# A ViT layer with a grouped expert FFN on one core: only the chosen groups' experts, ranked together, tokens picked by matmuls with 0/1 rows

## The chip, the cores and the metric

The kernel runs on one core of a Trainium2 chip. Its time is the device time of one execution in microseconds. Five engines work side by side, each through its own list of instructions in a fixed order, and wait for each other by semaphores: PE (matmul), DVE (vector), ACT (scalar), POOL (GpSimd) and SP, which here only issues DMAs.

## What is computed

Eight images of 128 x 128 pixels become 512 tokens (8 x 64) of 128 features: a gated patch embedding, one attention layer with rotary positions, and then the FFN, a mixture of 32 experts in 4 groups of 8. Only the FFN is touched here:

```python
x = inp.reshape(-1, d)                              # 512 tokens
gw = _topk_gate(x @ wg_group, GK, G)                # 2 of 4 groups per token, softmax of the two
z = _layernorm(x, ln_g, ln_b)
out = jnp.zeros_like(x)
for g in range(G):
    iw = _topk_gate(z @ wg_inner[g], EK, E)         # 2 of 8 experts per token in each group
    moe = jnp.zeros_like(z)
    for e in range(E):
        h = jax.nn.relu(z @ W1[g, e] + b1[g, e])
        moe = moe + iw[:, e:e + 1] * (h @ W2[g, e] + b2[g, e])
    y = _layernorm(z + moe, gln_g[g], gln_b[g])
    out = out + gw[:, g:g + 1] * y
return out.reshape(b, t, d) + inp
```

`gw` is zero for two of the four groups of every token, so their `y` does not count. Each expert is 128 -> 512 -> 128.

## The kernel before

The FFN runs as 32 units, one an expert (`SEQUENCE`). `up` (L519) multiplies the four 128-column chunks of `W1` by the unit's tokens. `W1` is split into two f16 halves (`w_hi` by ACT in `split_hi`, `w_lo` by DVE in `split_lo`), the tokens too, so a chunk takes three f16 matmuls (L538 to L540) into one PSUM bank. ACT, and for the last chunk of a sparse unit DVE, apply the bias and relu (L694, L1030). `down` (L542) is four f32 matmuls against `W2` (L549), which the trace counts as eight passes. ACT adds the bias (`take_output`, L701), PE turns the result back to tokens by rows (`turn_output`, L561), and DVE takes it (`take_turned`, L1032): into `y_tok` for DRAM, or, in a dense unit, at once with its gate into `mixed[g]`.

How wide a unit is: in each group the 8 experts are ranked by their token count. The expert of rank r in a group has at most 1024 / (r + 1) tokens, so its unit has the fixed capacity 512, 512, 342, 256, 204, 170, 146 or 128. Ranks 0 and 1 are dense: they take all 512 tokens. The first two units of the program are two fixed experts, also dense, so that there is work while the ranks are found. In all 10 units of 512 columns and 22 sparse ones, 9830 columns.

How a sparse unit gets its tokens: DVE computes for each token and group two rows in a DRAM table (`slot`). POOL scatters the tokens there (`scatter_tokens`, 32 indirect DMAs, L761), SP loads the rows of one unit back transposed (`load_tokens`, L362). Both tables were cleared by SP beforehand. A sparse unit's output goes to a second DRAM table (`store_output`, L371) and comes back by indirect gathers (`gather_outputs`, L771, 8 a group). `add_routed`, `normalize` and `add_output` on DVE finish a group; three groups in the course of the units (`ADD_AT`, `NORM_AT`, `OUT_AT`), the fourth at the end.

What sets the order: everything is written out by hand. In step n PE does `up(n, 0)`, `down(n-1, 0)`, `up(n, 1)`, the other downs of n-1, `up(n, 2)`, `up(n, 3)` and the turn of unit n-1 (or, where unit n is under 256 columns, the turn of n-1 one step later). ACT does two relus of n, the output of n-1, the other relus and `split_hi(n + 2)`. DVE does the relu of n, the taking of n-1 or n-2 and `split_lo(n + 2)`. SP keeps ten experts' weights in flight (`WRING`).

The lines between which the order of one step is set, on PE:

```python
for c in range(2):
    up(n, c); down(n - 1, c)          # (guards left out)
    if c == 0 and n >= 2 and not turned_soon(n - 1):
        turn_output(n - 2)
for c in (2, 3):
    down(n - 1, c)
up(n, 2); up(n, 3)
if n >= 1 and turned_soon(n):
    turn_output(n - 1)
```

## Time and profile before

| | us |
|---|---|
| median of 3 runs (196.62 to 198.3) | 197.75 |
| the profiled execution | 198.12 |
| its span, first to last instruction | 196.3 |
| PE busy | 170.8 (87%) |
| DVE busy | 121.5 (62%) |
| ACT busy | 104.2 (53%) |
| POOL busy | 71.5 (36%) |

Mean granted clock of PE: 0.964. In the span, 41.6 MB are moved by DMA.

How to read it: a busy share is a mean over stages with different limits. A matmul's duration holds the way through the pipeline, so two matmuls in a row overlap in the trace; what one costs in a stream is the distance from start to start. The same holds on DVE and ACT in part: an operation that waits for nothing starts before the one ahead of it has ended. Where several equal instructions are merged, the row gives their common length and the count.

### The profile page before, as it was taken

What the parts mean: (1) busy time and instruction counts of PE and PEld (TensorE: products, weight loads), DVE (VectorE), ACT (ScalarE), POOL (GpSimd) and SP (SyncE); (2) the same over time, 40 slices, a digit from 0 to 9 for tenths busy, and PEclk for the clock granted to TensorE, in tenths of its full rate; (3) what the DMA queues carried; (4) which work ended last, traced back from release to release, by engine and by line L of the source; (5) the groups of instructions that cost most, each with busy time, mean ns of one, the idle gap of its engine ahead of it and who ended that gap; (6) DMA issues with size and microseconds to landing.
All of it is one profiled execution on the core that took longest, in us unless ns stands there. A gap on an engine that the chain in (4) does not pass through costs nothing.

```text
span 196.3 us, 3447 instructions
## 1 busy us (share of the span) xinstructions
PE 170.8 (87%) x1035; PEld 110.4 (56%) x1035; DVE 121.5 (62%) x375; ACT 104.2 (53%) x220; POOL 71.5 (36%) x78
## 2 busy tenths in 40 slices
PE   6886968999988929995999998999999989999910
PEld 2642557764434414684779854479978964544400
DVE  1788795579993680444153621987679872446794
ACT  4332447337438422574556785466876866654410
POOL 6032200000078777777401771760000673770000
PEclk9999999999999997999699999999999999999975
DMA  5999999960099975569839999599589232110001
GB/s 174 388 347 425 420 414 393 395 228 5 3 272 391 415 240 152 174 182 231 270 64 280 275 353 251 162 205 248 155 245 313 59 98 82 40 53 13 0 2 53
DMA packets 29938, 41.56 MB, mean 212 GB/s; under 512 B 12896, under 2 KB 22624, under 8 KB 29920
## 3 DMA queue, kind: packets, MB, share of 16 engines
q1 hardware_dynamic: 27872, 37.15, 58.1%
q0 software_dynamic: 2048, 4.20, 7.9%
q8 instruction: 8, 0.13, 0.3%
q14 instruction: 10, 0.08, 0.1%
HBM read 21.82 MB, written 17.04 MB: 198 GB/s over the span
## 4 chain that ended last, share of the span: by engine, by line
PE 57%; DVE 16%; DMA 14%; issue 4%; POOL 4%; SPq 1%; ACT 1%; DVEq 0%; POOLq 0%
PE bank L549 25%; DMA z_slots<-z_rows 8%; PE bank L538 7%; PE bank L539 6%; PE bank L540 6%; PE bank L561 4%; POOL z_rows L761 4%; DMA mid<-mid_in 4%; DMA z_rows<-z_pair,slot 3%; PE bank L428 2%; DVE gate_in_inner L1061 1%; DVE gate_in_inner L1051 1%; PE bank L468 1%; PE bank L434 1%; PE bank L458 1%
## 5 line engine op out<-in xcount | busy, mean ns | idle before, releaser
L549 PE MATMUL bank<-probs_both,w_stage 128*128 128x512 f32 (+6 forms) x256 | 79.6, 435 | 0.3 <-DVE probs_both L1030 0.3
L694 ACT ACTIVATE probs_both<-bank,w_stage 128x512 f32<-128x512 f32 (+6 forms) x106 | 54.6, 532 | 19.3 <-PE bank L540 18.9
L549 PEld LDWEIGHTS bank<-probs_both,w_stage 128*128 128x128 f32 x256 | 43.9, 196 | 16.1 <-issue 10.5
L761 POOL DMA_INDIRECT z_rows<-z_pair,slot x32 | 32.3, 1010 | 39.6 <-DVE slot L1006 30.1
L701 ACT ACTIVATE y_T<-bank,w_stage 128x512 f32<-128x512 f32 (+6 forms) x32 | 16.5, 517 | 33.4 <-PE bank L549 33.2
L538 PE MATMUL bank<-z_slots,w_hi 128*128 128x342 f16 (+5 forms) x88 | 22.6, 263 | 6.4 <-DMA z_slots<-z_rows 6.4
L1030 DVE TENSOR_SCALAR probs_both<-bank,w_stage 128x342 f32<-128x342 f32 (+5 forms) x22 | 9.7, 441 | 27.1 <-PE bank L540 20.4
L904 DVE TENSOR_TENSOR w_lo<-w_stage,w_hi 128x512 f16<-128x512 f32 x32 | 22.0, 690 | 5.2 <-ACT w_hi L640 4.2
L539 PE MATMUL bank<-z_slots,w_hi 128*128 128x342 f16 (+5 forms) x88 | 22.6, 263 | 0.0
L540 PE MATMUL bank<-z_slots,w_lo 128*128 128x342 f16 (+5 forms) x88 | 22.5, 263 | 0.0
L640 ACT ACTIVATE w_hi<-w_stage 128x512 f16<-128x512 f32 x32 | 19.9, 626 | 3.9 <-DMA w_stage<-experts_in 3.9
L771 POOL DMA_INDIRECT qkT<-y_rows,slot x8 | 8.4, 1045 | 24.1 <-DMA y_rows<-y_tok 21.9
L538 PE MATMUL bank<-z_all,w_hi 128*128 128x512 f16 x40 | 15.1, 379 | 1.5 <-DVE w_lo L904 1.5
L561 PE MATMUL bank<-mid,y_T 128*128 128x128 f32 x85 | 15.0, 278 | 0.8 <-ACT y_T L701 0.8
L540 PE MATMUL bank<-z_all,w_lo 128*128 128x512 f16 x40 | 15.2, 379 | 0.0
L539 PE MATMUL bank<-z_all,w_hi 128*128 128x512 f16 x40 | 15.2, 379 | 0.0
L399 PE MATMUL bank<-warm 128*128 128x512 f16 x50 | 13.2, 417 | 1.5 <-POOLq L739 1.5
L538 PEld LDWEIGHTS bank<-z_slots,w_hi 128*128 128x128 f16 x88 | 8.8, 100 | 9.7 <-DMA z_slots<-z_rows 7.1
L561 PEld LDWEIGHTS bank<-mid,y_T 128*128 128x128 f32 x85 | 10.4, 141 | 5.4 <-ACT y_T L701 3.7
L771 POOL DMA_INDIRECT rot_a<-y_rows,slot x8 | 8.4, 1055 | 13.0 <-issue 13.0
L1041 DVE COPY y_tok<-bank 128x256 f32<-128x256 f32 (+2 forms) x22 | 9.1, 423 | 4.4 <-PE bank L561 4.2
L539 PEld LDWEIGHTS bank<-z_slots,w_hi 128*128 128x128 f16 x88 | 8.8, 100 | 5.4 <-issue 3.2
(185 smaller groups left out, 205.2 us busy)
## 6 DMA issues: line engine op xcount, KB each, us to landing
w_stage<-experts_in SPq DMA_DIRECT2D x32, 516.0 KB, 5.2
z_rows<-z_slots SPq DMA_DIRECT2D x4, 1536.0 KB, 18.0
y_rows<-z_slots SPq DMA_DIRECT2D x4, 512.0 KB, 7.5
y_rows<-z_slots SPq DMA_DIRECT2D x15, 128.0 KB, 5.9
y_rows<-y_tok SPq DMA_DIRECT2D x15, 128.0 KB, 3.8
mid<-mid_in SPq DMA_DIRECT2D x1, 964.0 KB, 7.3
y_rows<-y_tok SPq DMA_DIRECT2D x4, 192.0 KB, 4.3
ffn<-ffn_in SPq DMA_DIRECT2D x1, 631.0 KB, 8.3
```

Source lines behind the costliest of these rows:

```text
L399: nc.tensor.matmul(bank[spare][:], warm[:, 0:P], warm[:], start=True, stop=True)
L538: nc.tensor.matmul(o, w1_hi[:, n % SPLITS, cols], z_hi, start=True, stop=False)
L539: nc.tensor.matmul(o, w1_hi[:, n % SPLITS, cols], z_lo, start=False, stop=False)
L540: nc.tensor.matmul(o, w1_lo[:, n % SPLITS, cols], z_hi, start=False, stop=True).then_inc(up_done, 1)
L549: nc.tensor.matmul(bank[4 + n % 2][:, 0:CAP[r]], w2, hid[:, n % 2, c, 0:CAP[r]], start=(c == 0), stop=(c == HC - 1)).then_inc(down_done, 1)
L561: mm = nc.tensor.transpose(bank[6 + (n + 1) % 2][:, t * D:(t + 1) * D], y_T[:, n % 2, t * P:(t + 1) * P], ident)
L640: nc.scalar.activation(w1_hi[:, n % SPLITS, :], w_stage[:, n % WRING, W_AT:W_AT + H], ACT.Copy).then_inc(w1_hi_ready, 1)
L694: nc.scalar.activation(hid[:, n % 2, c, 0:cap], bank[c][:, 0:cap], ACT.Relu, bias=w_stage[:, n % WRING, c:c + 1]).then_inc(h_act, 1)
L701: nc.scalar.activation(y_T[:, n % 2, 0:cap], bank[4 + n % 2][:, 0:cap], ACT.Identity, bias=w_stage[:, n % WRING, B2_AT:B2_AT + 1]).then_in ...
L761: nc.gpsimd.indirect_dma_start(z_rows[g][:, :], bass.IndirectOffsetOnAxis(ap=slot[:, i:i + 1], axis=0), z_pair[:, c, :], None).then_inc(z_ ...
L771: nc.gpsimd.indirect_dma_start(y_pick[g][:, pick * NC + c, :], None, y_rows[g][:, :], bass.IndirectOffsetOnAxis(ap=slot[:, i:i + 1], axis= ...
L904: nc.vector.tensor_tensor(w1_lo[:, n % SPLITS, :], w_stage[:, n % WRING, W_AT:W_AT + H], w1_hi[:, n % SPLITS, :], ALU.subtract).then_inc(w ...
```

## The change

*Groups.* Of each token only the two groups with a nonzero gate count. A token then has four experts instead of eight. The token's two groups are called sets (i = 0, 1): `mixed`, `y_pick`, `y_gain` and the normalization run over two sets instead of four groups, and each set's group norm weights are fetched for each token from a DRAM table (`gather_norms`, 8 indirect DMAs).

*Ranks.* The 30 experts other than the two fixed ones are ranked together. With 2048 places in all, rank r has at most 2048 / (r + 1) tokens; ranks 0 to 4 are dense. Capacities of the 25 sparse units: 342, 292, 256, 228, 204, 186, 170, 158, 146, 136, 128 (wide) and 120, 114, 108, 102, 98, 94, 90, 86, 82, 78, 76, 74, 70, 68 (narrow).

*Order.* Two fixed units, three narrow ones (68, 70, 74), then eleven pairs of a wide and a narrow one, from 342 with 76 to 128 with 120, then the five dense units. Wide units have all four relus on ACT, narrow ones the last on DVE.

*Tokens.* The scatters, the transposing loads and the cleared token table are gone. DVE makes 0/1 rows (`select`: four operations, one a chunk of 128 tokens, `iota == place`), PE multiplies the tokens by them (`pick_z`: eight f16 matmuls into banks 6 and 7), DVE copies the result out (`move_z`). Sparse outputs still go through DRAM, now in one table with one gather stage after the last sparse unit (16 indirect DMAs).

*Ranking.* It is done in 32 partitions by 32 columns, with small matmuls to turn and spread the ranks (`turn_local`, `order_local`, `spread_ranks`).

```diff
-CAP = [min(N, -(-(TOP * N // (r + 1)) // 2) * 2) for r in range(RANKS)]
-DENSE = 2
+RANKED = G * E - FIXED
+DENSE = 5
+CAP = [N] * DENSE + [-(-(TOP * TOP * N // (r + 1)) // 2) * 2 for r in range(DENSE, RANKED)] + [N] * FIXED
...
+NARROW = [r for r in SPARSE if CAP[r] < P]
+WIDE = [r for r in SPARSE if CAP[r] >= P]
+SEQUENCE = ([RANKED + i for i in range(FIXED)] + NARROW[:-4:-1]
+            + [r for pair in zip(WIDE, NARROW[-4::-1]) for r in pair] + list(range(DENSE)))
+STORED = FIXED + len(SPARSE)
+ZRING, SELRING = 3, 3
...
-    return RELU_ACT if is_routed(n) else range(HC)
+    return RELU_ACT if is_sparse(n) and CAP[unit(n)] < P else range(HC)
...
-            def load_tokens(g, r):
-                sync.wait_ge(z_scattered[g], 16 * TOP * NC)
-                sync.dma_start_transpose(z_slots[:, g % 2, :, LOAD_AT[r]:LOAD_AT[r] + LOAD[r]],
-                                         z_rows[g][r * N:r * N + LOAD[r], :]).then_inc(z_landed[g % 2][r], 16)
...
+            def pick_z(n):
+                k, cap = n - FIXED, CAP[unit(n)]
+                if k == 0:
+                    pe.wait_ge(spread_ready, 1)
+                pe.wait_ge(sel_ready, k + 1)
+                reuse(pe, z_moved, k if two_banks(n) or two_banks(n - 1) else k - 1)
+                for part in range(2):
+                    o = bank[6 + part][:, 0:cap] if two_banks(n) else bank[6 + n % 2][:, part * cap:(part + 1) * cap]
+                    for c in range(NC):
+                        mm = nc.tensor.matmul(o, z_pair[:, c, part * D:(part + 1) * D], sel[:, k % SELRING, c, 0:cap], start=(c == 0), stop=(c == NC - 1))
+                mm.then_inc(z_picked_mm, 1)
...
                 if c == 0:
-                    reuse(pe, y_T_ready, n - 1)
+                    reuse(pe, y_tok_ready, n - 1)
...
+                if n == FIXED:
+                    spread_ranks()
+                    pick_z(n)
+                    pick_z(n + 1)
...
+                if n >= FIXED and is_sparse(n + 2):
+                    pick_z(n + 2)
...
+            def select(n):
+                k, r, cap = n - FIXED, unit(n), CAP[unit(n)]
+                reuse(dve, z_picked_mm, k - SELRING + 1)
+                for c in range(NC):
+                    ins = nc.vector.tensor_scalar(sel[:, k % SELRING, c, 0:cap], iota16[:, 0:cap], local_ranked[:, c, r:r + 1], None, ALU.is_equal)
+                ins.then_inc(sel_ready, 1)
+
+            def move_z(n):
+                dve.wait_ge(z_picked_mm, n - FIXED + 1)
+                if n - ZRING >= FIXED:
+                    dve.wait_ge(up_done, (n - ZRING + 1) * HC)
+                ...
+                    nc.vector.tensor_copy(z_slots[:, n % ZRING, :, 0:cap], bank[6 + n % 2][:, 0:2 * cap].rearrange("p (t x) -> p t x", t=2)).then_inc(z_moved, 1)
...
             for n in range(UNITS_OUT + 1):
+                if n >= FIXED and is_sparse(n + 1):
+                    move_z(n + 1)
                 for c in range(HC):
                     if n < UNITS_OUT and c not in on_act(n):
                         relu(n, c)
...
+                if n >= FIXED and is_sparse(n + SELRING):
+                    select(n + SELRING)
+                if n == 3:
+                    softmax_gates()
+                    find_groups()
+                if n == 5:
+                    find_places()
+                if n == 7:
+                    find_slots()
...
+                if n == UNITS_OUT - 1:
+                    add_picked(0)
+            normalize()
+            add_output()
```

The rows below are the instructions of one engine in program order; "[waits ...]" names the semaphores, xN counts equal ones. The first place is DVE in the middle of the sparse units. Before, three sparse units of 170, 146 and 128 columns (L1030 relu, L1041 output, L904 the w_lo split):

```order
L1030 TENSOR_SCALAR probs_both<-bank,w_stage 128x170 [waits down_done,up_done]
L1041 COPY y_tok<-bank 128x256 [waits y_turned]
L904 TENSOR_TENSOR w_lo<-w_stage,w_hi 128x512 [waits up_done,w1_hi_ready]
L1030 TENSOR_SCALAR probs_both<-bank,w_stage 128x146 [waits down_done,up_done]
L1041 COPY y_tok<-bank 128x256 [waits y_turned]
L904 TENSOR_TENSOR w_lo<-w_stage,w_hi 128x512 [waits up_done,w1_hi_ready]
L1030 TENSOR_SCALAR probs_both<-bank,w_stage 128x128 [waits down_done,up_done]
L1041 COPY y_tok<-bank 128x256 [waits y_turned]
L904 TENSOR_TENSOR w_lo<-w_stage,w_hi 128x512 [waits up_done,w1_hi_ready]
```

After, two units, the wide one of 170 and the narrow one of 98 columns (L1146 `move_z`, L1162 output, L937 the split, L1133 `select`, L1153 relu):

```order
L1146 CAST z_slots<-bank 128x2x98 [waits up_done,z_picked_mm]
L1162 COPY k_heads<-bank 128x256 [waits y_stored7,y_turned]
L937 TENSOR_TENSOR w_lo<-w_stage,w_hi 128x512 [waits up_done,w1_hi_ready]
L1133 TENSOR_SCALAR sel<-iota,local_ranked 128x102 [waits z_picked_mm]
L1133 TENSOR_SCALAR sel<-iota,local_ranked 128x102 x3
L1146 CAST z_slots<-bank 128x2x158 [waits up_done,z_picked_mm]
L1153 TENSOR_SCALAR probs_both<-bank,w_stage 128x98 [waits down_done,up_done]
L1162 COPY y_tok_own<-bank 128x128 [waits y_stored0,y_turned]
L937 TENSOR_TENSOR w_lo<-w_stage,w_hi 128x512 [waits up_done,w1_hi_ready]
L1133 TENSOR_SCALAR sel<-iota,local_ranked 128x146 [waits z_picked_mm]
L1133 TENSOR_SCALAR sel<-iota,local_ranked 128x146 x3
```

Three operations a unit have become seven in a wide and eight in a narrow unit, and the move of the next unit stands ahead of the relu of this one.

The second place is PE between the dense units at the start and the first sparse one. Before, the first sparse unit (342) follows the last two ups and the turn of a dense one and waits for its landing:

```order
L538 MATMUL bank<-z_all,w_hi 128x512 [waits h_act]
L539 MATMUL bank<-z_all,w_hi 128x512
L540 MATMUL bank<-z_all,w_lo 128x512
L561 MATMUL bank<-mid,y_T 128x128 [waits y_tok_ready,y_T_ready]
L561 MATMUL bank<-mid,y_T 128x128 x3
L538 MATMUL bank<-z_slots,w_hi 128x342 [waits w1_lo_ready,h_act,w1_hi_ready,z_landed0_2]
L539 MATMUL bank<-z_slots,w_hi 128x342
```

After, the first sparse unit (68) comes behind the second fixed one (L528 `order_local`, L585 a turn, L579 down, L535 `spread_ranks`, L547 `pick_z`, L568 up):

```order
L528 MATMUL bank<-by_rank,localT 128x32 [waits by_rank_ready,localT_ready]
L528 MATMUL bank<-by_rank,localT 128x32 x3
L585 MATMUL bank<-mid,v_heads 128x128 [waits y_T_ready]
L585 MATMUL bank<-mid,v_heads 128x128 x3
L579 MATMUL bank<-probs_both,w_stage 128x512 [waits h_act] x4
L535 MATMUL bank<-diagonals,ones_rows 128x64 [waits ranked_ready,diagonals_ready]
L547 MATMUL bank<-sel,z_pair 128x68 [waits sel_ready,spread_ready]
L547 MATMUL bank<-sel,z_pair 128x68 x7
L547 MATMUL bank<-sel,z_pair 128x70 [waits sel_ready]
L547 MATMUL bank<-sel,z_pair 128x70 x7
L568 MATMUL bank<-z_slots,w_hi 128x68 [waits w1_lo_ready,h_act,w1_hi_ready,z_moved]
```

The wait for a DMA has become waits for DVE's `spread_ready`, `sel_ready` and `z_moved`; two dense units have left this place.

The third place is the end of DVE's list. Before, behind the last unit's turn (L1061 gathered rows, L1051 the last dense output, then the fourth group's normalization):

```order
L1061 SCALAR_TENSOR_TENSOR gate_in_inner<-shifted,top,gate_in_inner 128x128 [waits y_gathered3,dve_chain]
L1061 SCALAR_TENSOR_TENSOR gate_in_inner<-shifted,top,gate_in_inner 128x128 x3
L1061 SCALAR_TENSOR_TENSOR gate_in_inner<-shifted,top,gate_in_inner 128x128 [waits dve_chain]
L1061 SCALAR_TENSOR_TENSOR gate_in_inner<-shifted,top,gate_in_inner 128x128 x3
L1051 SCALAR_TENSOR_TENSOR gate_in_inner<-bank,gate_rank,gate_in_inner 128x128 [waits y_turned,y_added]
L1051 SCALAR_TENSOR_TENSOR gate_in_inner<-bank,gate_rank,gate_in_inner 128x128 x3
L1071 BN_STATS y_stats<-gate_in_inner 128x6 [waits y_tok_ready]
L1071 BN_STATS y_stats<-gate_in_inner 128x6 x3
L1074 BN_AGGR y_mv<-y_stats 128x2 [waits dve_chain]
```

After (L1178 gathered rows of both sets, L1168 the last dense output for both, then both normalizations):

```order
L1178 SCALAR_TENSOR_TENSOR gate_n<-rot_a,pick_gate,gate_n 128x128 [waits y_gathered0,y_tok_ready]
L1178 SCALAR_TENSOR_TENSOR gate_n<-rot_a,pick_gate,gate_n 128x128 x3
L1178 SCALAR_TENSOR_TENSOR gate_n<-rot_a,pick_gate,gate_n 128x128 [waits dve_chain]
L1178 SCALAR_TENSOR_TENSOR gate_n<-rot_a,pick_gate,gate_n 128x128 x3
L1178 SCALAR_TENSOR_TENSOR gate_in<-rot_b,pick_gate,gate_in 128x128 [waits y_gathered1,dve_chain]
L1178 SCALAR_TENSOR_TENSOR gate_in<-rot_b,pick_gate,gate_in 128x128 x3
L1178 SCALAR_TENSOR_TENSOR gate_in<-rot_b,pick_gate,gate_in 128x128 [waits dve_chain]
L1178 SCALAR_TENSOR_TENSOR gate_in<-rot_b,pick_gate,gate_in 128x128 x3
L1168 SCALAR_TENSOR_TENSOR gate_n<-bank,dense_gate,gate_n 128x128 [waits y_turned,dve_chain]
L1168 SCALAR_TENSOR_TENSOR gate_n<-bank,dense_gate,gate_n 128x128 x3
L1168 SCALAR_TENSOR_TENSOR gate_in<-bank,dense_gate,gate_in 128x128 x4
L1186 BN_STATS y_stats<-gate_n 128x6 [waits y_tok_ready]
```

Sixteen operations with gathered rows and eight with the last output stand here instead of eight and four, and the normalization has two sets of rows.

## Rows read from the trace of the kernel before

**Rows 1.** Windows: stretch, length, busy us by engine, granted clock, DMA.
```profile
73.00:76.40 3.40, 3.40 (x9) 1.64 (x10) 0.55 (x3) 0.55 (x1) 2.49 (x4) 0.50 0.55 135
...
113.40:163.90 50.50, 49.37 (x326) 36.12 (x325) 34.04 (x105) 34.70 (x81) 19.40 (x20) 1.00 0.76 205
...
187.55:196.30 8.75, 0.00 (x0) 0.00 (x0) 6.16 (x28) 0.50 (x2) 0.00 (x0) 0.59 0.11 31
```

**Rows 2.** The chain that ended last, 54 to 73 us: start, us, what.
```profile
54.53 1.16 POOL z_rows L761
...
64.58 5.40 DMA z_rows<-z_pair,slot
...
70.06 2.89 DMA z_slots<-z_rows
```

**Rows 3.** Timeline of PE, 64 to 69 us: start, us, line, op, shape, count.
```profile
64.88 2.74 PE L549 MATMUL bank<-probs_both,w_stage 128*128 128x512 f32 x6
...
67.45 0.38 PE L538 MATMUL bank<-z_all,w_hi 128*128 128x512 f16 x1
...
68.75 0.60 PE L561 MATMUL bank<-mid,y_T 128*128 128x128 f32 x4
```

**Rows 4.** Timeline of PE, around 111 us, units of 128 and 512 columns.
```profile
110.75 0.22 PE L538 MATMUL bank<-z_slots,w_hi 128*128 128x128 f16 x1
...
111.09 0.38 PE L538 MATMUL bank<-z_all,w_hi 128*128 128x512 f16 x1
```

**Rows 5.** Timeline of PE, 43 to 50 us, matmuls with few columns.
```profile
43.47 1.03 PE L499 MATMUL bank<-ffn,zhatT 128*128 128x4 f32 x8
...
44.36 0.63 PE L502 MATMUL bank<-mid,zT 128*128 128x128 f32 x4
...
49.55 0.25 PE L516 MATMUL bank<-picks,warm 128*128 128x32 f16 x4
```

**Rows 6.** Groups by line and shape: count, busy us, mean ns, idle before.
```profile
L904 DVE TENSOR_TENSOR w_lo<-w_stage,w_hi 128x512 f16<-128x512 f32 x32 | 22.0, 690 | 5.2 <-ACT w_hi L640 4.2
...
L1041 DVE COPY y_tok<-bank 128x256 f32<-128x256 f32 x15 | 6.1, 414 | 0.0
...
L1030 DVE TENSOR_SCALAR probs_both<-bank,w_stage 128x342 f32<-128x342 f32 x4 | 2.3, 575 | 13.5 <-PE bank L540 6.9 <-issue 6.6
...
L1030 DVE TENSOR_SCALAR probs_both<-bank,w_stage 128x128 f32<-128x128 f32 x3 | 1.1, 351 | 0.9 <-PE bank L540 0.9
...
L694 ACT ACTIVATE probs_both<-bank,w_stage 128x204 f32<-128x204 f32 x12 | 5.1, 428 | 1.2 <-PE bank L540 1.1
...
L640 ACT ACTIVATE w_hi<-w_stage 128x512 f16<-128x512 f32 x32 | 19.9, 626 | 3.9 <-DMA w_stage<-experts_in 3.9
...
L538 PEld LDWEIGHTS bank<-z_slots,w_hi 128*128 128x128 f16 x88 | 8.8, 100 | 9.7 <-DMA z_slots<-z_rows 7.1 <-issue 0.7 <-ACT probs_both L694 0.5
```

**Rows 7.** Timeline of DVE, 185 to 193 us, the tail.
```profile
185.91 2.31 DVE L1061 SCALAR_TENSOR_TENSOR gate_in_inner<-shifted,top,gate_in_inner 128x128 f32<-128x128 f32 x8
...
189.42 0.87 DVE L1071 BATCH_NORM_STATS2 y_stats<-gate_in_inner 128x6 f32<-128x128 f32 x4
...
190.33 0.38 DVE L1074 BATCH_NORM_AGGREGATE y_mv<-y_stats 128x2 f32<-128x6 f32 x4
...
192.12 0.16 DVE L1095 SCALAR_TENSOR_TENSOR y_small<-y_small 128x4 f32<-128x4 f32 x1
```

**Rows 8.** Timeline of DVE, 40 to 42 us, one-source operation from SBUF.
```profile
40.68 1.12 DVE L941 TENSOR_SCALAR zhat<-h,mv,small 128x128 f32<-128x128 f32 x4
```

**Rows 9.** Timeline of PE, 158 to 160 us; in brackets the idle time.
```profile
158.20 0.52 PE L549 MATMUL bank<-probs_both,w_stage 128*128 128x146 f32 x2 [0.26 <-DVE probs_both L1030]
...
159.33 0.38 PE L538 MATMUL bank<-z_all,w_hi 128*128 128x512 f16 x1 [0.28 <-DVE w_lo L904]
```

**Rows 10.** Gathers by line; DMA issues (count, KB, us to landing).
```profile
L771 POOL DMA_INDIRECT shifted<-y_rows,slot x8 | 7.7, 958 | 4.9 <-DMA y_rows<-y_tok 2.7 <-issue 2.1
...
y_rows<-y_tok SPq DMA_DIRECT2D x15, 128.0 KB, 3.8
```

547 lines of the change are left out of this document (308 added, 239 removed).

## The prediction

> **What bounds the kernel now.** I read the busy time by stages first. From 113.4 to 163.9 us PE is busy for 49.4 of 50.5 us, far above the other engines: in the expert units nothing else ends last [rows 1]. Between 73.0 and 76.4 us the same work ran at a granted clock of 0.50, that is 1.2 GHz, after PE had stood idle; after PE's last instruction 8.75 us are left, with DVE busy for 6.2 of them [rows 1]. The chain of waits shows why PE stood idle before 73 us: POOL scatters the tokens row by row (the first indirect DMA at 54.5 us), the last lands 5.4 us after 64.6, and the transposing load takes 2.9 us more [rows 2]. So there are three things to price: PE's work, the way to the first sparse unit, and the tail on DVE.
>
> **PE's price for a column.** In the timeline of PE, six f32 passes over 512 columns lie between 64.88 and 67.45 us, 0.428 us each, and six f16 matmuls of 512 between 67.45 and 68.75, 0.216 us each; the four transposes behind them stand 0.11 apart [rows 3]. At 128 columns six f16 matmuls take 110.75 to 111.09 us, 0.056 each: the price is proportional to columns [rows 4]. It is not so for f32: eight passes over 4 columns lie between 43.47 and 44.36 us, 0.111 each, which is what 132 columns cost; f16 has no such floor there, four matmuls of 32 columns take 0.25 us together, hardly more than one alone [rows 5]. A unit of c columns has 12 f16 matmuls up, 4 f32 matmuls (8 passes) down and one transpose a tile; a 512-wide unit is 12 x 0.216 + 8 x 0.428 + 0.44 = 6.46 us.
>
> **The change, step by step.**
> *Columns.* Before: 32 units with 9830 columns in all (10 of 512). After, by the new capacities: seven units of 512, eleven wide ones of 342 down to 128 (2246 columns, 23 tiles), fourteen narrow ones of 120 down to 68 (1260 columns): 7090. Each sparse unit gains eight f16 matmuls that pick its tokens.
> - Wide: 20 f16 matmuls and 8 f32 passes are 15.1 ns a column: 2246 x 15.1 = 33.9, and 23 x 0.11 = 2.5: 36.4 us.
> - Narrow: 20 x 0.42 = 8.4 ns a column, 10.6 us; the down passes stand at their floor, 14 x 8 x 0.112 = 12.5; turns 1.5: 24.6 us.
> Together 61 us for 25 sparse units.
>
> *To the first sparse unit.* Everything up to 44.8 us, where the return of z ends [rows 5], stays. Removed: 32 scatters, 22 transposing loads, clears of 10 MB. What was hidden behind them was two dense units; those now come last. PE now runs the two fixed units (2 x 6.46, less the last turn: 12.5), four transposes (0.44), four f32 matmuls of 32 columns and one of 64 at the floor of two passes each (1.1), 14.1 us; then come four hand-overs with DVE (the counts, the rank copies, the first 0/1 rows, the first move), some 0.7 us each with a short operation inside: 2.8. The first sparse unit starts at 44.8 + 16.9 = 61.7 us instead of 73.0. The experts' numbers now come out of eight operations of 32 columns instead of six of 256, one operation later, so SP asks for the weights at about the same time as now; its queue has the clears and the transposing loads no longer.
>
> *The new work on DVE.* A sparse unit costs four selections and one move (a copy of 2c columns out of PSUM). No row shows f16 in and out. Bounds: from above the PSUM form, 351 ns at 128 columns, 575 at 342; the other operations of DVE stand there too, 690 ns for the w_lo split, 414 for a two-tile copy [rows 6]. From below nothing under what bn_aggr costs, four in 0.38 us [rows 7]. Nearest is the f32 form from SBUF, four in 1.12 us, 0.26 apart, with two scalars a partition [rows 8]; with one scalar and half the bytes I take 0.15 (narrow) and 0.20 (wide). Groups of four: 0.6 and 0.8 us. The Trainium skill (VectorE: DVE Perf Modes, the perf-mode tier table) has 16-bit SBUF operands run four elements a cycle; by its formula, an estimate, four narrow selections would take 0.34 us and the sum below would fall by some 3.5 us. No row of this trace shows that mode.
>
> *The ring of waits.* PE would need 3.28 us for a wide unit (204) and 1.8 for a narrow one, 5.05 for the pair. But DVE works strictly in its order, and the pair is a ring: end of up in the wide unit, relu (0.43) and w_hi (0.63) on ACT, which with overlap end 1.15 later; w_lo split 0.69; four selections 0.6; the move of the next wide unit 0.55; a relu of the narrow unit 0.3; the copy of an older output 0.25: 3.5 us until PE may start the next wide unit and its first down [rows 6]; then PE still has 1.9 us of that unit. That is 5.4 us; every unit adds a wait of about the size that narrow units show now, 0.26 and 0.28 us [rows 9], of which I count 0.13 a unit as new. So 0.6 us a pair over PE's work: 11 x 0.6 = 6.6.
> - The first three narrow units are too short to hide DVE (two outputs of 512 to copy, splits, the 342 selection): 3 us.
> - Softmax, group and slot numbers are put between units 3 and 7 on DVE: 2 us of their 4 come through.
> - PE is half idle around 62 to 66 us; one stretch at 1.2 GHz as at 73 us costs at most 1.7 [rows 1]; I take 1.2.
> Sparse stage: 61 + 6.6 + 3 + 2 + 1.2 = 73.8 us, to 135.5.
>
> *Five dense units last.* 2.6 (the first one's up) + 4 x 6.46 + 3.43 (last down) + 1.6 (the output through ACT and its turn) = 33.5. DVE's eight operations for each take 2.3 of 6.46 us. Last turn at 169.0.
>
> *Tail.* Now: eight additions 2.31 us, four bn_stats 0.87, four bn_aggr 0.38, small steps of 0.2 [rows 7]. Two sets are now normalized at once at the end: take, bn_stats, bn_aggr, gain, output double: 1.1 + 0.8 + 0.3 + 1.05 + 1.15 = 4.4. Also DVE has 2.3 (unit 30) + 2 x 2.3 (gathered rows) ahead of the last unit and is 1.4 us later than now. 8.75 + 5.8 = 14.5 us. The return of outputs costs nothing as long as the dense stage covers it: the last sparse output leaves about 4 us into it, 3.8 us to land, 16 gathers of 0.96 + 0.3 us (20.2), some 2.5 to land: 30.5, and DVE asks at 34 [rows 10]. Without that cover all 16 gathers, some 22 us, would be in the open. The eight gathers of norm rows run on POOL, which then has nothing else, and are needed 60 us later.
>
> **The sum.** 44.8 + 16.9 + 73.8 + 33.5 + 14.5 = 183.5 us of span, against 196.3. The profiled execution took 198.12 us, 1.8 over its span and 0.4 over the median of 197.75. So **185 us**, 6.5% faster.
>
> **The rivals.**
> - *No ring:* DVE and ACT stay ahead, PE's work alone counts: 185 - 6.6 - 1.2 = 177. For it: PE is 98% busy now with three engines in such a ring [rows 1]. Against it: that DVE had two operations a unit beside relu, now it has seven. Chance 0.14.
> - *Selections at the PSUM price:* 0.25 and 0.35 apart instead of 0.15 and 0.20; only the narrow group lies on the ring, 0.4 x 14 = 5.6: 191. Chance 0.13.
> - *The clock falls more often:* narrow units end in waits, and four stretches at 1.2 GHz instead of one cost 5 more: 190. Against it: now the clock fell only behind idle PE, and stayed at 1.00 from 113 us on, through the units of 146 and 128 columns [rows 1]. Chance 0.06.
> - *Narrow f16 matmuls wait for their weights.* A load of 128 weight columns takes 0.10 us [rows 6], and at 128 moving columns the matmuls stand 0.056 apart [rows 4]. If they stand no closer with fewer, a narrow unit costs 20 x 0.018 = 0.36 more, 5 in all: 190. Halfway to the whole load, at 0.08, it would be 20 x 0.042 x 14 = 12: 197, no change. The four matmuls of [rows 5] speak against both. Chance 0.05. The Trainium skill (TensorE: Matmul & The Clock Gate, back-to-back issue gap) gives 81 ns for each pair of load and matmul at 128 columns as a sustained rate, which would be that 197; the trace shows 56.
> - *Slower: lockstep.* DVE's queue puts the move of unit n+1 and the relu of unit n in one line, and PE waits for both. If each of the two waits costs a full hand-over of 0.27 with the operation in front of it (0.35 to 0.55) in the open, a unit loses 0.75 us more than I count: 25 x 0.75 = 19, 204 us. It decides from 0.5 us a unit on (12.6 / 25). Against it: moves are written one unit ahead, selections three. Chance 0.06.
>
> **How the numbers follow.** Forecast, 180 to 189: 0.56. The range must take in 177 and 191 and the edges of their terms: 176.5 to 195 leaves out the lockstep, the 197, and what lies under PE's own work. Faster by over 1% (a measurement of this kernel tells about 1% from no change): forecast, no ring, PSUM price, clock, and the 190 among the f16 rivals, 0.90. Within 1%: 0.04. Slower: 0.06.
>
> **What would show it.** Right: first sparse matmul at about 61 to 62 us, no indirect DMA before it; wide-narrow pairs of 7 us at 342 falling to under 5; dense units 6.46 apart; about 14 us behind the last turn. Selections 0.15 to 0.2 apart tell the DVE price. Wrong would be: PE idle over 0.5 us before every unit, released by the move or the copy (lockstep); granted clock under 1.00 after 70 us; DVE waiting for the gathered rows.

## The result and the profile after

The changed kernel takes **185.32 us** (median of 4 runs, 183.96 to 187.68) against 198.03 for the kernel before on the same chip: a ratio of 0.934, 95% interval 0.925 to 0.943, which leaves out the slow execution of 187.68. Forecast were 185 us and a range of 176.5 to 195. The profiled execution took 186.48 us, with a span of 184.6.

| stage (by start and end in the trace) | forecast | measured |
|---|---|---|
| start to the first sparse up | 61.7 | 62.74 |
| sparse units, to the first dense up at 135.57 | 73.8 | 72.83 |
| five dense units, to the end of the last turn (169.47 + 4 x 0.11 = 169.9) | 33.5 | 34.3 |
| behind the last turn | 14.5 | 14.7 |
| span | 183.5 | 184.6 |

Windows of the changed kernel. Columns as in [rows 1]: stretch, length, busy us (and instructions) of PE, its weight loads, DVE, ACT and POOL, granted clock, share of the DMA engines, GB/s.

```profile
64.25:71.05 6.80, 6.50 (x44) 5.37 (x45) 4.81 (x19) 2.32 (x7) 0.00 (x0) 0.51 0.96 364
73.11:135.57 62.46, 60.41 (x639) 53.81 (x636) 46.39 (x165) 44.64 (x122) 7.32 (x8) 1.00 0.70 219
135.57:169.96 34.39, 33.61 (x130) 16.86 (x130) 23.50 (x83) 18.94 (x31) 15.54 (x16) 1.00 0.13 37
169.96:184.60 14.64, 0.17 (x2) 0.00 (x0) 11.96 (x54) 0.51 (x2) 0.00 (x0) 0.62 0.06 18
```

PE is busy for 60.4 of 62.46 us in the eleven pairs, at a clock of 1.00. Ahead of them stands a stretch of 6.8 us at 0.51 in the window, 1.2 GHz; in [rows 1] it was 3.4. DVE is busy for 46.4 of the pairs' 62.46 us, 74%, far from full, and yet the chain of waits runs through it (start, us, engine, what):

```profile
63.80 0.70 DVE sel L1133 x4
...
114.33 0.71 DVE sel L1133 x4
...
119.59 0.72 DVE sel L1133 x4
```

Where POOL's scatters and the transposing load stood at this point [rows 2], the selections stand now, once in every late pair (after these at 124.82 and 130.03), and at the start in front of the third narrow unit. From 165.4 us on this chain is DVE alone. The timeline of PE shows the first of these waits, and how closely narrow f16 matmuls follow each other:

```profile
62.74 0.20 PE L568 MATMUL bank<-z_slots,w_hi 128*128 128x68 f16 x1
...
63.10 0.19 PE L570 MATMUL bank<-z_slots,w_lo 128*128 128x68 f16 x1
...
64.55 0.67 PE L547 MATMUL bank<-sel,z_pair 128*128 128x74 f16 x8 [1.25 <-DVE sel L1133]
```

The twelve matmuls of the 68-column unit stand 0.033 us apart (11 steps in 0.36 us), each with a weight load of its own; the price by columns is 68 x 0.42 ns = 0.029. Then PE waits 1.25 us for the 74-column selection.

The two weight loads behind a matmul, from the groups by line and shape (count, busy us, mean ns, idle before), next to that of [rows 6]:

```profile
L579 PEld LDWEIGHTS bank<-probs_both,w_stage 128*128 128x128 f32 x256 | 39.8, 195 | 11.9 <-issue 7.7 <-DVE k_heads L1162 0.9 <-DVE y_tok_own L1162 0.7
...
L568 PEld LDWEIGHTS bank<-z_slots,w_hi 128*128 128x128 f16 x100 | 10.5, 105 | 1.9 <-DVE z_slots L1146 1.2
```

An f32 load takes about twice an f16 load, 0.195 against 0.105 us. DVE in one late pair, a narrow unit of 108 columns between two wide ones:

```profile
124.21 0.69 DVE L937 TENSOR_TENSOR w_lo<-w_stage,w_hi 128x512 f16<-128x512 f32 x1 [1.03 <-ACT w_hi L675]
124.82 0.72 DVE L1133 TENSOR_SCALAR sel<-iota,local_ranked 128x114 f16<-128x114 f16 x4
125.46 0.43 DVE L1146 CAST z_slots<-bank 128x272 f16<-128x272 f32 x1
125.81 0.32 DVE L1153 TENSOR_SCALAR probs_both<-bank,w_stage 128x108 f32<-128x108 f32 x1
126.05 0.28 DVE L1162 COPY k_heads<-bank 128x128 f32<-128x128 f32 x1
```

DVE waits 1.03 us for `w_hi`, splits, selects, moves, does the relu, copies; PE meanwhile:

```profile
122.95 0.64 PE L547 MATMUL bank<-sel,z_pair 128*128 128x136 f16 x8
...
124.13 0.97 PE L579 MATMUL bank<-probs_both,w_stage 128*128 128x146 f32 x6
124.94 0.21 PE L568 MATMUL bank<-z_slots,w_hi 128*128 128x108 f16 x1
...
125.60 0.57 PE L547 MATMUL bank<-sel,z_pair 128*128 128x114 f16 x8 [0.21 <-DVE sel L1133]
...
126.13 0.22 PE L570 MATMUL bank<-z_slots,w_lo 128*128 128x136 f16 x1
126.38 0.36 PE L579 MATMUL bank<-probs_both,w_stage 128*128 128x108 f32 x1
```

It picks when the selection is done (125.60): the four selections that end at 125.54 hold it. In front of the last row the queue of DVE shows up a second time: the first down of the narrow unit starts at 126.38, 0.25 us behind the matmul ahead of it where 0.06 is the spacing, as soon as DVE's copy (126.05 + 0.28) is done. Such a wait is shorter than a matmul's modelled length and so has no bracket; it is seen from start to start.

The tail, as in [rows 7]:

```profile
166.41 1.12 DVE L1168 SCALAR_TENSOR_TENSOR gate_in<-bank,dense_gate,gate_in 128x128 f32<-128x128 f32 x4
167.56 2.31 DVE L1178 SCALAR_TENSOR_TENSOR gate_n<-rot_a,pick_gate,gate_n 128x128 f32<-128x128 f32 x8
169.91 2.31 DVE L1178 SCALAR_TENSOR_TENSOR gate_in<-rot_b,pick_gate,gate_in 128x128 f32<-128x128 f32 x8
172.26 1.13 DVE L1168 SCALAR_TENSOR_TENSOR gate_n<-bank,dense_gate,gate_n 128x128 f32<-128x128 f32 x4
```

The take of unit 30 ends at 167.5, the gathered rows of both sets follow (2.31 us each), and only at 172.26 the take of the last unit, although its turn is done at 169.9.

### The profile page after: what moved, and what is told of

It reads as the page before. It is cut to its first block, busy times and chain, and to the rows that moved or that the text cites. A ratio compares the mean times of both kernels' runs of the same rounds, so it can differ in the third digit from the quotient of the medians.

```text
span 184.6 us, 3848 instructions
## 1 busy us (share of the span) xinstructions
PE 156.9 (85%) x1233; PEld 110.4 (60%) x1233; DVE 131.0 (71%) x464; ACT 96.9 (52%) x224; POOL 29.4 (16%) x39
## 4 chain that ended last, share of the span: by engine, by line
PE 61%; DVE 25%; issue 5%; DMA 4%; ACT 3%; SPq 1%; DVEq 0%; ACTq 0%
PE bank L579 24%; PE bank L568 6%; PE bank L547 5%; PE bank L569 5%; PE bank L570 5%; DMA mid<-mid_in 4%; PE bank L585 4%; DVE sel L1133 3%; PE bank L421 2%; DVE w_lo L937 2%; DVE gate_n L1168 1%; DVE gate_in L1168 1%; DVE gate_n L1178 1%; DVE gate_in L1178 1%; PE bank L461 1%
## 5 line engine op out<-in xcount | busy, mean ns | idle before, releaser
L579 PE MATMUL bank<-probs_both,w_stage 128*128 128x512 f32 (+25 forms) x256 | 64.6, 378 | 0.2
L729 ACT ACTIVATE probs_both<-bank,w_stage 128x512 f32<-128x512 f32 (+25 forms) x114 | 49.9, 458 | 19.4 <-PE bank L570 18.8
L579 PEld LDWEIGHTS bank<-probs_both,w_stage 128*128 128x128 f32 x256 | 39.8, 195 | 11.9 <-issue 7.7
L937 DVE TENSOR_TENSOR w_lo<-w_stage,w_hi 128x512 f16<-128x512 f32 x32 | 22.0, 689 | 12.5 <-ACT w_hi L675 12.3
L736 ACT ACTIVATE v_heads<-bank,w_stage 128x512 f32<-128x512 f32 (+25 forms) x32 | 14.3, 446 | 22.7 <-PE bank L579 22.5
L568 PE MATMUL bank<-z_slots,w_hi 128*128 128x68 f16 (+24 forms) x100 | 21.2, 228 | 0.9 <-DVE z_slots L1146 0.8
L569 PE MATMUL bank<-z_slots,w_hi 128*128 128x68 f16 (+24 forms) x100 | 21.2, 228 | 0.0
L570 PE MATMUL bank<-z_slots,w_lo 128*128 128x68 f16 (+24 forms) x100 | 21.0, 226 | 0.0
L547 PE MATMUL bank<-sel,z_pair 128*128 128x68 f16 (+24 forms) x200 | 17.6, 234 | 2.9 <-DVE sel L1133 1.8
L1133 DVE TENSOR_SCALAR sel<-iota,local_ranked 128x68 f16<-128x68 f16 (+24 forms) x100 | 19.1, 257 | 0.1
L547 PEld LDWEIGHTS bank<-sel,z_pair 128*128 128x128 f16 x200 | 12.7, 100 | 5.5 <-DVE sel L1133 2.7
L585 PE MATMUL bank<-mid,v_heads 128*128 128x128 f32 x65 | 12.9, 283 | 0.8 <-ACT v_heads L736 0.8
L568 PEld LDWEIGHTS bank<-z_slots,w_hi 128*128 128x128 f16 x100 | 10.5, 105 | 1.9 <-DVE z_slots L1146 1.2
L568 PE MATMUL bank<-z_all,w_hi 128*128 128x512 f16 x28 | 10.6, 379 | 0.3 <-DVE w_lo L937 0.3
L569 PE MATMUL bank<-z_all,w_hi 128*128 128x512 f16 x28 | 10.6, 379 | 0.0
L585 PEld LDWEIGHTS bank<-mid,v_heads 128*128 128x128 f32 x65 | 8.7, 154 | 2.6 <-ACT v_heads L736 1.6
```

The lines of the kernel that those rows point to most:

```text
L547: mm = nc.tensor.matmul(o, z_pair[:, c, part * D:(part + 1) * D], sel[:, k % SELRING, c, 0:cap], start=(c == 0), stop=(c == NC - 1))
L568: nc.tensor.matmul(o, w1_hi[:, n % SPLITS, cols], z_hi, start=True, stop=False)
L569: nc.tensor.matmul(o, w1_hi[:, n % SPLITS, cols], z_lo, start=False, stop=False)
L570: nc.tensor.matmul(o, w1_lo[:, n % SPLITS, cols], z_hi, start=False, stop=True).then_inc(up_done, 1)
L579: nc.tensor.matmul(bank[4 + n % 2][:, 0:cap], w2, hid[:, n % 2, c, 0:cap], start=(c == 0), stop=(c == HC - 1)).then_inc(down_done, 1)
L585: mm = nc.tensor.transpose(bank[4 + n % 2][:, t * D:(t + 1) * D], y_T[:, n % 2, t * P:(t + 1) * P], ident)
```

## The experiments

Below, "start" is the time from the first sparse up to the up of the 342 unit, "pairs" from there to the first dense up. In the changed kernel: 10.37 and 62.46 us. In the kernel e12 below, whose PE and DVE do the same up to there, the clock stayed at 1.00 in these stages: 63.95 to 72.57 to 135.08, so 8.62 and 62.51. Five executions have the same instructions in the pairs (the changed kernel, e6, e7, e12 and e13), and their pairs take 62.45 to 62.51 us: differences of 0.1 us can be told in this stage. The start of e12 in a window, columns as above:

```profile
63.95:72.57 8.62, 5.83 (x82) 5.09 (x82) 8.36 (x32) 5.21 (x15) 0.97 (x1) 1.00 1.06 392
```

DVE is busy for 8.36 of the 8.62 us: the start is DVE's. In the changed kernel's execution the clock cost 1.75 us of the start and nothing of the pairs. PE's work by the prices of the prediction is 5.1 and 55.0 us, so what the start-to-start distances exceed these prices by is **3.5 us in the start and 7.4 in the pairs**. For short these are called waits below, but not all of them are. Sorted by the place where the distance is too long, the pairs' 7.4 us are: 1.7 in front of the picks, 1.4 in front of the first downs (in the late pairs for DVE's copy), 0.95 in front of the up of 256 columns, 0.5 in front of the first dense up, 1.9 between an f32 pass and the next, and some 0.9 in the f16 matmuls, a few ns each (0.048 us apart at 108 columns where the price is 0.046). So about 4.6 us are waits for other engines, and the other 2.8 are mostly PE's own, which the prices leave out.

**e1: one selection of four.**
```diff
-                for c in range(NC):
+                for c in range(1):
                     ins = nc.vector.tensor_scalar(sel[...], iota16[...], local_ranked[...], None, ALU.is_equal)
```


> Left out: the 0/1 rows of three of the four token chunks (they stay zero), so DVE does one selection a unit instead of four. Ring through DVE's queue (split, four selections, move, relu, copy between the end of a wide unit's up and PE's next pick): the narrow group costs 0.48 us less in the ring; the waits in front of the picks (1.7 us over the pairs) go, and the third narrow unit's pick comes 0.45 us earlier. Span 2.5 to 3.5 us shorter than the changed kernel's 184.6. PE itself as the bound (weight loads of the f32 matmuls that short f16 matmuls don't cover): under 1 us.

Measured: 182.47 us (182.25 to 183.22, ratio 0.922), span 181.4. The kernel leaves out the rows of three of the four token chunks; PE's matmuls are the same. Pairs 72.08 to 132.41, 60.33: 2.1 us off. Start 9.57, 0.8 off, with the same fall of the clock. The selections are on the path: the ring theory's 2.5 to 3.5 us (3.2 in the span), not the "under 1". In front of the picks nothing is left of the 1.7 us. But 5.3 us of the pairs' 7.4 stay, so the three selections are less than a third of it.

**e2: selections ahead of the split.**
```diff
+                    if n >= FIXED and is_sparse(n + SELRING):
+                        select(n + SELRING)
                     for later in splits_due(n):
                         split_lo(later)
-                if n >= FIXED and is_sparse(n + SELRING):
-                    select(n + SELRING)
```


> The selections stand ahead of the w_lo split in DVE's list, in the 0.4 to 0.9 us in which DVE waits for ACT's w_hi. Ring: the picks no longer wait behind w_hi and w_lo; the 1.7 us in front of the picks go and pairs from 158 columns on fall below 5.2 us each: 1.5 to 2.5 us faster. PE as the bound: within 0.5 us. Against both: if w_lo, now 0.64 us later in the wide step, becomes the late one, PE waits in front of the up of the unit and nothing is gained.

Measured: 185.45 us (184.54 to 186.35, ratio 0.939 [0.930, 0.948]): the time does not show it. The trace does: pairs 72.80 to 133.67, 60.87, 1.6 us off. DVE at the same place as above:

```profile
121.82 0.72 DVE L1133 TENSOR_SCALAR sel<-iota,local_ranked 128x114 f16<-128x114 f16 x4
123.13 0.69 DVE L937 TENSOR_TENSOR w_lo<-w_stage,w_hi 128x512 f16<-128x512 f32 x1 [0.58 <-ACT w_hi L675]
```

The selection of 114 columns starts at 121.82, right behind the copy, and the wait for `w_hi` comes after it. PE:

```profile
124.09 0.21 PE L570 MATMUL bank<-z_slots,w_lo 128*128 128x108 f16 x1
124.14 0.56 PE L547 MATMUL bank<-sel,z_pair 128*128 128x114 f16 x8
```

The pick follows the up's last matmul by 0.05 us, without a wait. In front of all the picks of the pairs 0.3 us is left instead of 1.7. The clock may be why the median hides it, which is not shown: this kernel's profiled execution had it at 0.50 from 20.1 to 23.5 us and two of its four runs a mean clock of 0.936. So a forecast of 1.5 to 2.5 us is right for the stage and cannot be told in the total.

**e3: no alternation.**
```diff
-            + [r for pair in zip(WIDE, NARROW[-4::-1]) for r in pair] + list(range(DENSE)))
+            + WIDE + NARROW[:-3] + list(range(DENSE)))
```


> The eleven wide units in a row, then the eleven narrow ones. Ring: a narrow unit among narrow ones needs 0.61 (split) + 0.63 (selections) + 0.35 (move) + 0.24 (relu) + 0.28 (copy) = 2.1 us of DVE with hand-overs to ACT in between, against 1.8 to 2.0 of PE: 0.4 to 0.6 us a unit lost, 4 to 6 us; the wide units lose their waits of some 2 us. Net 2 to 4 us slower than the changed kernel. PE as the bound: order is worth nothing, within 1 us.

Measured: 186.47 us (184.94 to 187.25, ratio 0.941 [0.932, 0.950]), not to be told from the changed kernel. In the trace start and pairs together 63.63 to 135.44, 71.8, against 71.1 in e12: 0.7 us slower, not 2 to 4. PE in two narrow units in a row:

```profile
120.10 0.21 PE L568 MATMUL bank<-z_slots,w_hi 128*128 128x98 f16 x1
...
122.41 0.20 PE L568 MATMUL bank<-z_slots,w_hi 128*128 128x94 f16 x1
```

A narrow unit takes 2.31 us here where PE's work is 1.81 (12 x 0.041 + 8 x 0.038 + 8 x 0.112 + 0.11): DVE and ACT do hold it, as the ring says, by some 0.3 us of the 0.5 (0.2 in front of the first down, 0.1 in front of the pick); 0.14 are the two changes from f16 to f32. But the wide units in a row lose little: the eleven from 73.19 to 110.36 us wait for 2.1 us, the narrow ones for 5.9, together 8.0 where the pairs had 7.4. Most of the waits are only placed elsewhere. Alternation, which I had not priced apart, is worth 0.7 us here, not 2 to 4.

**e4: the four downs together.**
```diff
-                    if n >= 1 and c not in early:
+                    if n >= 1 and c not in early and not is_sparse(n - 1):
                         down(n - 1, c)
 ...
-                for c in (2, 3):
+                for c in (0, 1, 2, 3) if is_sparse(n - 1) else (2, 3):
```


> The four f32 downs of a sparse unit stand together behind the second up instead of one behind the first and three behind the second: one change from f16 to f32 a unit instead of two. PE as the bound: 25 x 0.07 us for the f32 weight load that is not covered, and the waits in front of the first down (1.4 us over the pairs), 2 to 3 us faster. Ring: where DVE holds PE, what PE saves is waited away: under 1 us, or slightly slower because the output comes 0.2 us later to ACT.

Measured: 183.94 us (182.99 to 184.29, ratio 0.928 [0.921, 0.936]), by the time alone not to be told from the changed kernel; pairs 72.52 to 133.37, 60.85: 1.6 us off, where 2 to 3 were expected of PE as the bound. In the changed kernel the six passes of 146 columns take 124.13 to 124.94, 0.81 us, where 6 x 0.124 = 0.74 would do, and two passes 0.31 instead of 0.25. The second pass is late each time, as if the first had to wait for its weights: the load takes 0.19 us, and the three f16 matmuls ahead of it only 0.14. In e4, where the first down waits for nothing else, what is lost shrinks as these matmuls grow, from 0.08 us behind 76 columns to 0.06 behind 120 and 0.02 behind 146; behind 186 and more nothing is lost. Rows of e4:

```profile
119.97 1.08 PE L579 MATMUL bank<-probs_both,w_stage 128*128 128x102 f32 x8
120.89 0.23 PE L568 MATMUL bank<-z_slots,w_hi 128*128 128x146 f16 x1
...
121.43 0.65 PE L547 MATMUL bank<-sel,z_pair 128*128 128x136 f16 x8
```

Eight passes of 102 columns in 0.92 us, 8 x 0.112 = 0.90: one change a unit, and the first down no longer meets DVE's copy. The edit does two things at once, and the start-to-start distances of the pairs tell them apart: between the f32 passes 1.9 us become 0.8, mostly PE's own work that my sum did not know (0.4 of it were lost only where the first down had waited); in front of the first downs 1.4 become 0.0, which is the last link of the ring. It is not all gained: in front of the picks PE waits for 2.4 us instead of 1.7 (at 121.43, 0.16 behind the last matmul's slot), which is the ring taking its share.

**e5: DVE's start, and the numbers later.**
```diff
                     select(FIXED + 1)
+                    select(FIXED + 2)
+                    split_lo(FIXED)
+                    take_turned(n - 1)
                     keep_ranks()
-                    split_lo(FIXED)
                     move_z(FIXED)
-                    take_turned(n - 1)
                     split_lo(FIXED + 1)
-                    select(FIXED + 2)
 ...      (softmax_gates, find_groups: n == 3 -> 9; find_places, find_slots: n == 5, 7 -> STORED)
```


> DVE's list in front of the first sparse unit: the third selection, the first w_lo split and the copy of the first output (0.69 + 0.61 + 0.60 us) stand in the 2.7 us in which DVE waits for PE's spread of the ranks; softmax and group numbers (1.1 us) go behind unit 9, place and slot numbers (2.0 us) to the dense stage. If DVE's queue is what held the first three narrow units (3.3 to 3.6 us of waits in front of picks and of the first up): first sparse up to the 342 unit's up in 6 to 7 us instead of 8.7 (10.4 with a clock of 0.5), the 1 us wait before the up of the 256 unit gone; 3 to 4 us faster. If ACT or the weights' DMA hold these units: under 1 us.

Measured: 183.63 us (182.54 to 184.34, ratio 0.930 [0.917, 0.943]), by the time alone not to be told from the changed kernel. Start 63.89 to 71.23, 7.34 (1.3 off e12's 8.62); pairs to 133.19, 61.96 (0.5 off). Half of what was expected. The trace says where the rest of the start went; of the pairs, the wait in front of the 256 unit's up is gone, but with the numbers behind unit 9 there is one of 0.8 us in front of the 228 unit's. DVE and then PE:

```profile
66.06 0.69 DVE L937 TENSOR_TENSOR w_lo<-w_stage,w_hi 128x512 f16<-128x512 f32 x1 [1.22 <-ACT w_hi L675]
```

```profile
67.99 1.33 PE L547 MATMUL bank<-sel,z_pair 128*128 128x342 f16 x8 [1.00 <-DVE z_slots L1146]
```

DVE now waits 1.22 us for ACT's `w_hi`, which stands behind the 512-column output and a relu in ACT's queue (64.61 to 66.03), and the pick of the 342 unit then waits for the move behind it. The wait has moved one engine on. So DVE's queue held the start, but ACT was right behind it.

**e6: filling matmuls before and behind the first sparse up.**
```diff
+                    warm_up(4, 7)      # 4 f16 matmuls of 256 columns ahead of pick_z(n)
 ...
+                if n == FIXED:
+                    warm_up(12, 6)     # 12 more behind the up
```


> Adds 4 f16 matmuls of 256 columns in front of the first pick and 12 behind the first sparse unit's up, into parts of PSUM that nobody reads, in stretches where PE only waits (0.5 and 1.25 us in the trace). If PE's idleness made the granted clock fall to 0.50 for 6.8 us from 65 us on: it stays at 1.00 there, the 1.7 us that the stretch costs beside its waits come back in those executions that had it, 183 us. If the fall has another cause: the same stretch at 0.50, and 0 to 0.3 us slower.

Measured: 184.26 us (183.8 to 185.63, ratio 0.936 [0.923, 0.949]). The profiled execution kept 1.00 everywhere up to the tail:

```profile
62.23:70.85 8.62, 7.09 (x94) 6.14 (x94) 8.36 (x32) 5.21 (x15) 0.97 (x1) 1.00 1.03 381
```

Its start is 8.62 us, e12's to the hundredth. So two executions without a fall there have 8.62 us, and three with one (the changed kernel, e7 and e13) have 10.36 to 10.37: the clock's cost is 1.75. That these matmuls prevent the fall is not shown: e12 had none there without them, and one of the four runs had a mean clock of 0.955 again.

**e7: the first set's gathered rows one unit earlier.**
```diff
-                if n == UNITS_OUT - 1:
+                if n == UNITS_OUT - 2:
                     add_picked(0)
```


> The adding of the first set's gathered rows (2.35 us of DVE) stands one unit earlier, in the 4.3 us in which DVE waits for the last but one dense unit's turn. DVE's work behind the last unit as the end of the kernel: its last taking starts with the last turn at 170.2 instead of 172.26, and everything behind it is 2.0 us earlier. PE's last turn as the end: nothing.

Measured: 183.92 us (183.24 to 186.0, ratio 0.930 [0.913, 0.946]), by the time alone not to be told from the changed kernel. DVE:

```profile
162.25 2.37 DVE L1178 SCALAR_TENSOR_TENSOR gate_n<-rot_a,pick_gate,gate_n 128x128 f32<-128x128 f32 x8
...
171.38 1.13 DVE L1168 SCALAR_TENSOR_TENSOR gate_n<-bank,dense_gate,gate_n 128x128 f32<-128x128 f32 x4 [0.36 <-PE bank L585]
```

The rows of the first set are added at 162.25, in DVE's idle time; the last take now waits 0.36 us for its turn instead of standing behind additions. From the last turn's end to the end of the span 12.6 us instead of 14.6, the 2.0 expected: DVE's list, not PE, set the end, as the prediction's tail had it.

**e8: e2, e4, e5 and e7 together.**


> Selections ahead of the split, the four downs of a sparse unit together, the start and the tail of the two kernels above. If the parts add up: pairs -3.0 (both rings: picks' waits and f32 weight loads), start -3, numbers -1, tail -2: 9 us off, 175 to 177. If each only moves the wait to the next engine in the ring (ACT with 2.2 to 2.5 us a unit): 179 to 181.

Measured: **176.95 us** (175.78 to 178.05), ratio 0.899 [0.885, 0.913], faster than both kernels. Windows of the sparse units and of the time behind PE's last instruction:

```profile
61.95:126.89 64.94, 63.22 (x715) 58.46 (x716) 51.50 (x182) 47.05 (x135) 8.70 (x8) 1.00 0.83 263
161.60:173.90 12.30, 0.00 (x0) 0.00 (x0) 9.69 (x46) 0.51 (x2) 0.00 (x0) 0.62 0.07 21
```

The sparse stage is 64.94 us, 6.2 less than e12's 71.13, more than the parts' 1.6 + 1.6 + 1.8. With only one of them, the next wait of the ring took part of it back (in e4 the picks waited for 2.4 us); with all, the picks of the pairs wait for 0.0 us, and 4.8 us are left over PE's work of 60.1, some 2 of them PE's own.

**e10: e8 with more filling matmuls.**
```diff
-WARM = {"weights": 11, "gated": 14, "xhat": 8, "zhat": 14, "z": 3}
+WARM = {"weights": 11, "gated": 17, "xhat": 14, "zhat": 14, "z": 3}
 ...      (and 4 + 4 of e6's matmuls)
```


> The four edits together (as the kernel with all of them) and more matmuls into unread parts of PSUM where PE only waits: 3 and 6 more at 13 to 18 us, 4 of 256 columns in front of the first pick, 4 behind the first sparse up. If the granted clock of 0.50 (at 21 us in some executions, at 65 us in others) comes behind idle PE: no execution has it any more, mean clock 0.97 or more in all of them, and the spread of 175.8 to 178.1 us shrinks to its lower end, 175.5 to 176.2. If the falls come by themselves: same spread, two groups about 2 us apart.

Measured: 177.76 us (176.05 to 178.19), ratio 0.901: no gain, and five of six runs at a mean clock of 0.965 or 0.966. In the profiled execution the fall stands in another place; window, then PE ahead of it:

```profile
30.45:33.85 3.40, 3.40 (x32) 2.46 (x30) 1.60 (x3) 1.88 (x4) 0.00 (x0) 0.50 0.00 0
```

```profile
28.92 0.63 PE L451 MATMUL bank<-mid,probs_both 128*128 128x128 f32 x4 [1.33 <-ACT probs_both L709]
30.15 0.88 PE L451 MATMUL bank<-mid,probs_both 128*128 128x128 f32 x4 [0.61 <-ACT probs_both L709]
```

It comes behind the waits of 1.33 and 0.61 us in the attention, which the changed kernel has too (1.33 and 0.60) without a fall there. Filling these places is not enough.

**e13: fewer filling matmuls**, in the changed kernel.
```diff
-WARM = {"weights": 11, "gated": 14, "xhat": 8, "zhat": 14, "z": 3}
+WARM = {"weights": 11, "gated": 4, "xhat": 1, "zhat": 14, "z": 3}
```


> The changed kernel with fewer filling matmuls at the start (4 instead of 14 ahead of the gated patches, 1 instead of 8 ahead of the normalized tokens), so that PE idles some 2 us longer at 11 and 1.5 us longer at 16 us. If the clock falls behind idle PE: every execution falls to 0.50 in the first 25 us (mean clock under 0.96 in all of them, 1 to 3 us slower). If the falls come by themselves: the same mixture as the changed kernel (0.951 to 0.971).

Measured: 186.42 us (185.77 to 188.52), ratio 0.944 [0.933, 0.955], mean clock 0.925 to 0.952 in every run. PE, and the window of the fall:

```profile
13.92 1.13 PE L411 MATMUL bank<-mid,gated 128*128 128x128 f32 x8 [2.93 <-DVE gated L896]
...
18.23 1.25 PE L416 MATMUL bank<-mid,xhat 128*128 128x128 f32 x4 [2.96 <-DVE xhat L921]
```

```profile
15.10:25.30 10.20, 6.76 (x12) 2.98 (x12) 5.82 (x21) 2.33 (x7) 1.26 (x1) 0.50 0.00 1
```

The fall begins behind the wait of 2.93 us and lasts 10.2 us, and there is a second one at 66.3, where the changed kernel has its own. All four runs lie under 0.96, as expected for a fall behind idle PE; of the changed kernel's six two do (0.942 and 0.951). That speaks for more time at 1.2 GHz with more idle time; the medians, 186.42 and 185.32, cannot be told apart. Which of several waits of 1.2 to 1.5 us brings a fall in a given execution is not shown: e2 to e5 and e12 fall at 20 us, the changed kernel and e1 at 64, e7 at both, e6, e8 and e11 at none, with much the same waits of PE ahead of 20 us. That stays open.

**e11: e8 without alternation** (the edit of e3).


> The four edits together, with the wide units in a row and then the narrow ones. With the ring loosened, alternation is what still covers DVE and ACT in the narrow units: DVE needs 2.1 us a narrow unit, ACT three relus, the output and w_hi, some 1.9 to 2.1, against 1.65 to 1.95 us of PE with the downs together: 11 x 0.2 to 0.4 us, 2 to 4.5 us slower than with alternation. If order is worth nothing, as it was without these edits: within 1 us.

Measured: 177.09 us (176.27 to 178.46), ratio 0.901 [0.895, 0.907], against 176.95 with it. Sparse stage 61.91 to 127.45, 65.5 against 64.9. My 2 to 4.5 us were wrong a second time: with selections first and the downs together, the narrow units in a row take 2.19 us (120 columns) to 1.94 (82), 0.1 to 0.3 over PE's work, and the pairs pay nearly as much in other places. In the time the two orders cannot be told apart; in the trace alternation is worth 0.6 us.

**e12: the output gathers later**, in the changed kernel.
```diff
+            pool.wait_ge(up_done, (STORED + 3) * HC)
             for i in range(TOP):
                 gather_outputs(i)
```


> The changed kernel, with the 16 output gathers held back until the third dense unit's up has ended (151.9 instead of 142.3 us in its trace). The dense units as the cover of the gathers: the second set's last gather ends 9.6 us later, at 172.0, some 1.5 to 2.5 us to land, DVE asks at 169.9: 3.6 to 4.6 us slower, and a wait in front of the second set's gathered rows. If the cover had 10 us to spare: no change.

Measured: 190.01 us (188.59 to 191.55), ratio 0.960. POOL's first gather at 152.19 instead of 142.28, and on DVE:

```profile
167.06 2.32 DVE L1179 SCALAR_TENSOR_TENSOR gate_n<-rot_a,pick_gate,gate_n 128x128 f32<-128x128 f32 x8
173.67 2.31 DVE L1179 SCALAR_TENSOR_TENSOR gate_in<-rot_b,pick_gate,gate_in 128x128 f32<-128x128 f32 x8 [4.28 <-DMA rot_b<-y_rows,slot]
```

A wait of 4.28 us for the second set's rows, and 18.9 us behind the last turn instead of 14.6. The last gather ends at 171.98, and its rows are used 1.7 us later; in the changed kernel it ends at 162.40, and DVE asks at 169.91. So the dense stage does cover the gathers, with 169.91 - 162.40 - 1.7 = 5.8 us to spare; beyond that the delay stands in the time, 4.7 us between the medians.

## Why the prediction was right, and where it was not

**Columns and PE's price: right, but for small terms.** 61 us for 25 sparse units; by the same prices over the trace's own matmuls 60.1. The floor of the narrow f32 passes (0.112) is as stated. The f16 matmuls cost a few ns more than columns say, 0.033 us instead of 0.029 at 68, together some 0.9 us in the pairs, and the f32 passes behind short f16 matmuls 1.9 us more.

**The way to the first sparse unit: 1.0 late, with two errors that nearly cancel.** 0.6 of it lies ahead of the change: the first fixed unit's up started at 45.44, against 44.83 before. From there it took 17.3 us instead of 16.9. PE waits for 1.8 us, from start to start, in three places (before 50.37, 61.93 and 62.74), not 2.8 in four. Its work is 15.5 us instead of 14.1: the matmuls that count the picks (50.37 to 50.89) were left out of the sum, and the first two picks, which stand here, were counted with the sparse units.

**Selections: right.** 0.15 and 0.20 us were taken. From start to start they stand 0.155 apart at 98 columns (109.03 to 109.65 for four) and 0.22 at 342:

```profile
65.52 0.96 DVE L1133 TENSOR_SCALAR sel<-iota,local_ranked 128x342 f16<-128x342 f16 x4
66.40 0.30 DVE L1146 CAST z_slots<-bank 128x148 f16<-128x148 f32 x1
...
109.03 0.71 DVE L1133 TENSOR_SCALAR sel<-iota,local_ranked 128x98 f16<-128x98 f16 x4
109.65 0.51 DVE L1146 CAST z_slots<-bank 128x340 f16<-128x340 f32 x1
```

The rival with the PSUM price, 0.25 and 0.35, is out. So is the estimate by the Trainium skill (VectorE: DVE Perf Modes, the perf-mode tier table): 0.34 us for four narrow ones; the trace has 0.62, and the measurement decides. By the formula of that estimate an operation grows by 0.064 us from 98 to 342 columns, and the distance does (0.155 to 0.219); what the estimate has too low is the fixed part, by 0.07 us an operation.

**The ring: right in its links, its sum in part by luck.** Forecast were 3 (start), 6.6 (pairs) and 2 (numbers on DVE), 11.6 in all; measured 3.5 + 7.4 = 10.9. The chain that I wrote out, end of up, relu and `w_hi`, split, selections, move, relu, copy, first down, with 3.5 us, is in the late pairs what I wrote: the wide unit's up ends at 122.95, the narrow unit's first down is let go at 126.38, 3.43 us later. The late pairs then come at 5.26 us (wide ups at 115.49, 120.76, 126.02); 5.4 were forecast. But it does not hold every pair alike, as I had counted: the wide pairs lose less to it. Of the pairs' 7.4 us only 1.7 + 1.4 (picks and first downs) and 0.5 in front of the first dense up are the ring, 0.9 are the numbers on DVE, and some 2.8 are mostly PE's own, for which I had no term. That PE lost about what the ring did not take is luck. e2 and e4 bear the parts out: the selections' place in the list is worth 1.6 us, and the four downs together take off 1.1 between f32 passes and 1.4 in front of the copy, of which the picks take 0.7 back.

**The clock: half.** One stretch at 1.2 GHz was counted with 1.2 us; it lasted 6.8 us instead of 3.4, at a cost of 1.75. The kernel before had two, from 73.0 and from 93.5 us, of which the prediction named the first. As a rival, four stretches for 5 us more, it did not come. In other executions the fall came at 20 us instead, for 3.4 us; e12, which has it there, reaches the first sparse up 1.2 us later than the changed kernel (63.95 against 62.74).

**Numbers on DVE: right.** 2 us were to come through. In e12, where the clock did not fall in the start, the first numbers stand 1.1 us long in front of the move that a pick waits for (DVE, then PE):

```profile
70.10 0.17 DVE L1054 TENSOR_SCALAR top<-top 128x20 f32<-128x20 f32 x1
...
71.22 0.50 DVE L1144 CAST z_slots<-bank 128x342 f16<-128x342 f32 x1
```

```profile
72.30 0.43 PE L547 MATMUL bank<-sel,z_pair 128*128 128x76 f16 x8 [1.45 <-DVE z_slots L1145]
```

With the 0.79 us in front of the 256 unit's up, where the place numbers stand, that is 1.9. In the changed kernel's own profile the same pick (72.84) waits for only 0.39, because PE, at 1.2 GHz, was later itself.

**Dense units 34.3 for 33.5, tail 14.7 for 14.5: right.** The 0.8 lies in the bounds of the stage: the last sparse unit's downs (136.22 to 136.43 and 137.19 to 137.85) and two turns of sparse units, 1.1 us together, stand behind the first dense up, and the forecast had them with the sparse units. The last output's way through ACT and its turn took 1.4 us (168.52 to 169.91), where 1.6 were counted. The cover of the gathers was argued from issue times, with 3.5 us to spare; e12 shows it, and 5.8.

**The rivals.** No ring, 177: the waits are there; but e8, with 10.9 us of them down to 4.8 and 2 us from the tail, reaches this time. Narrow f16 matmuls that wait for their weights: 0.033 us apart at 68 columns, so the rival's floor of 0.056 is out, and with it 0.08. The Trainium skill (TensorE: Matmul & The Clock Gate, back-to-back issue gap) has 81 ns at 128 columns; no narrow unit here shows such a floor. The f32 passes do seem to wait for theirs, 0.06 to 0.08 us at each change from f16 matmuls of 120 columns or fewer, which the rival had not named. Lockstep, 0.75 us a unit: the one wait of that kind, the copy behind the relu, costs about 0.2 in a pair from the 204 unit on.

## What to carry to other kernels

Price an engine ring as a chain with start-to-start distances, and then ask for every link which instruction stands ahead of it in its queue without needing to: moving four selections in front of a split that waits anyway took 1.6 us off, and moving one addition into an idle gap 2.0. Undo one wait and look at once for the next in the ring; alone the edits gave 5.0 us of the sparse stage, together 6.2. An order that looks clever (wide and narrow in turn) should be tried without it; here it was worth 0.6 to 0.7 us. A sum that comes out right is checked term by term: here the ring's waits were fewer, and what PE's price left out made up for them.

## What was not expected of the hardware

- The first f32 pass behind three f16 matmuls of 76 to 120 columns takes 0.06 to 0.08 us more than its price, behind 186 and more nothing (e4). That fits its weight load of 0.195 us, which three matmuls of 108 columns (0.14 us) are too short to hide.
- Narrow f16 matmuls with a weight load each follow at 0.033 us (68 columns), though one such load is shown with 0.10 us.
- The granted clock went to 0.50 ahead of the tail in 11 of the 14 profiled executions, before and after included: first at 15, 20, 30, 64 or 73 us, for 3.4 to 10.2 us, mostly with edits that do not touch these places. Differences under 2 us between these kernels are told from the stages of the trace rather than from the medians.
